# Two pair sums over states move from VectorE to POOL in a pipelined state-space and expert kernel

## What was changed

Both pair sums become instructions of POOL. The one of slots 8 to 11 stands in POOL's queue after the product of state 14, the one of slots 12 to 15 after the product of state 15 (and after the inversion of a norm of the middle stage, where there is one). VectorE keeps the quad sums and the totals; each quad waits for its own semaphore.

```diff
+        last_done = sem("last_done")
...
-            def sum_pairs(b, q):
-                a = 4 * q
-                dve.wait_ge(hC_done, b * NS + 4 * q + 4)
-                if q == 2:
-                    dve.wait_ge(quad_added[1], 16 * added(b))
-                nc.vector.tensor_tensor(hC[:, a:a + 2, 0:length(b)], hC[:, a:a + 2, 0:length(b)], hC[:, a + 2:a + 4, 0:length(b)], ALU.add).then_inc(quad_done, 1)
-
             def sum_quad(b, q):
                 a = 4 * q
-                dve.wait_ge(quad_done, 2 * added(b) + q - 3)
+                dve.wait_ge(quad_done if q == 2 else last_done, added(b))
...
-                    if n == 0 and middle is not None and middle >= PE_SUMMED:
-                        sum_pairs(middle, 2)
...
                     elif n == 0 and middle is not None:
                         sum_quad(middle, 2)
                         sum_total(middle, 2)
-                        sum_pairs(middle, 3)
                         sum_quad(middle, 3)
                         sum_total(middle, 3)
...
                     if n == 15 and middle is not None:
                         invert(3, middle)
+                    if n == 15 and scan is not None and scan >= PE_SUMMED:
+                        pool.wait_ge(hC_done, scan * NS + NS)
+                        nc.gpsimd.tensor_tensor(hC[:, 12:14, 0:length(scan)], hC[:, 12:14, 0:length(scan)],
+                                                hC[:, 14:16, 0:length(scan)], ALU.add).then_inc(last_done, 1)
+                    if n == 14 and scan is not None and scan >= PE_SUMMED:
+                        pool.wait_ge(hC_done, scan * NS + 12)
+                        pool.wait_ge(quad_added[1], 16 * added(scan))
+                        nc.gpsimd.tensor_tensor(hC[:, 8:10, 0:length(scan)], hC[:, 8:10, 0:length(scan)],
+                                                hC[:, 10:12, 0:length(scan)], ALU.add).then_inc(quad_done, 1)
```

## The program it belongs to

```python
def step(h, inp):
    dA_t, dBx_t, C_t = inp
    h = h * dA_t + dBx_t                     # 16 states n for each channel d
    y = jnp.einsum('bdn,bn->bd', h, C_t)     # sum over the 16 states
    return (h, y)
...
y = ys.transpose(1, 0, 2) + xc * D_param
y = y * jax.nn.silu(z)
return jnp.einsum('btd,ed->bte', y, out_proj_w)
```

## Where the time went without the edit

| | |
|---|---|
| Median of 3 runs | 514.2 us (513.58 to 520.03) |
| Profiled execution, its own time | 515.29 us |
| Its span | 513.5 us |
| Busy: PE, DVE, ACT, POOL | 443.1, 403.3, 410.3, 362.1 us |
| State product on POOL (L993), mean | 1216 ns, 144 times |
| Pair sums on VectorE (L760) | 10 over 1,024 columns, 4 over 512; median 1213 ns |
| Accumulating DMAs (L985), issue to landing | 5.1 to 8.6 us |

### Profiler output for the unedited kernel

The page is one execution under the profiler, slowest core; times in us unless marked ns, Lnnn a source line. Parts: engine busy times, 40 slices in busy tenths (PEclk is TensorE's granted clock), DMA queues, the critical chain, the costliest instruction groups (busy, mean ns, idle before and its releaser), DMA issues.

```text
span 513.5 us, 8093 instructions
## 1 busy us (share of the span) xinstructions
PE 443.1 (86%) x2549; PEld 339.3 (66%) x2549; DVE 403.3 (79%) x827; ACT 410.3 (80%) x787; POOL 362.1 (71%) x405
## 2 busy tenths in 40 slices
PE   0769688699799979998899889978998998999996
PEld 0545244346568866886578667966797687888885
DVE  2456897697998899989997999899989759866331
ACT  2499778487999879986999699869896978876673
POOL 3456886968699489966797599769976865765121
PEclk9999989899999999998999999999999999999999
DMA  7643232044036321735056506650543253050000
GB/s 235 208 173 159 110 138 82 4 163 164 2 70 179 142 105 29 196 114 179 4 163 165 184 2 165 167 185 3 133 114 103 34 127 107 26 81 1 22 11 10
DMA packets 20235, 54.69 MB, mean 107 GB/s; under 512 B 1985, under 2 KB 13809, under 8 KB 15073
## 3 DMA queue, kind: packets, MB, share of 16 engines
q1 hardware_dynamic: 16640, 41.60, 22.4%
q0 software_dynamic: 3552, 12.58, 12.5%
HBM read 39.24 MB, written 2.36 MB: 81 GB/s over the span
## 4 chain that ended last, share of the span: by engine, by line
PE 46%; ACT 23%; DVE 17%; issue 8%; POOL 4%; SPq 1%; DMA 1%; POOLq 0%; DVEq 0%; ACTq 0%
PE pO L476 13%; PE pH L466 10%; ACT dA L547 6%; PE pG L401 6%; PE pG L422 5%; PE pG L430 4%; DVE hs L865 3%; ACT hm L599 2%; PE pH L444 2%; DVE pBC L753 2%; ACT L547 2%; PE pBC L433 2%; ACT xn L554 2%; POOL hC L993 2%; ACT L680 2%
## 5 line engine op out<-in xcount | busy, mean ns | idle before, releaser
L993 POOL TENSOR_TENSOR hC<-hs,hC 128x512 f32<-128x512 f32 (+1 forms) x144 | 172.6, 1216 | 51.7 <-DVE hs L865 51.6
L865 DVE TENSOR_TENSOR_SCAN hs<-dA,pBC 128x512 f32<-128x512 f32 (+1 forms) x128 | 146.2, 1142 | 0.3
L476 PEld LDWEIGHTS pO<-m2w,hm 128*128 128x128 f32 x1024 | 122.2, 192 | 12.9 <-issue 11.2
L476 PE MATMUL pO<-m2w,hm 128*128 128x128 f32 x1024 | 127.3, 276 | 2.1 <-ACT ym L567 1.5
L466 PE MATMUL pH<-x3T,m1wp 128*128 128x512 f32 (+1 forms) x432 | 112.2, 395 | 10.1 <-ACT hm L599 10.1
L753 DVE TENSOR_TENSOR pBC<-u,pBC 128x512 f32<-128x512 f32 (+1 forms) x144 | 90.1, 627 | 29.3 <-PE pBC L433 29.1
L599 ACT ACTIVATE hm<-pH 128x512 f32<-128x512 f32 (+1 forms) x144 | 72.5, 548 | 29.7 <-PE pH L466 28.4
L466 PEld LDWEIGHTS pH<-x3T,m1wp 128*128 128x128 f32 x432 | 73.9, 191 | 29.6 <-ACT hm L599 12.6
L547 ACT ACTIVATE dA<-delta,negA 128x512 f32<-128x512 f32 (+1 forms) x144 | 84.5, 667 | 0.2
L433 PE MATMUL pBC<-bc,sel 96*128 96x512 bf16 (+1 forms) x144 | 52.7, 368 | 21.9 <-DVE hs L865 20.3
L973 POOL TENSOR_TENSOR xs<-xs,ym 128x512 f32<-128x512 f32 (+1 forms) x36 | 44.6, 1239 | 29.3 <-DVE ym L837 29.3
(11 more groups left out here) (109 smaller groups left out, 643.6 us busy)
## 6 DMA issues: line engine op xcount, KB each, us to landing
hC<-crows SPq DMA_DIRECT2D x28, 1024.0 KB, 4.6
hC<-hC POOLq DMA_DIRECT2D x10, 1024.0 KB, 6.9
hC<-crows SPq DMA_DIRECT2D x8, 512.0 KB, 3.8
hC<-hC POOLq DMA_DIRECT2D x4, 512.0 KB, 5.2
out<-xs SPq DMA_DIRECT2D x7, 256.0 KB, 5.3
hid<-in_moe_w SPq DMA_DIRECT2D x1, 1024.0 KB, 6.3
m2w<-in_moe_w SPq DMA_DIRECT2D x1, 1024.0 KB, 6.8
xs<-in_x SPq DMA_DIRECT2D x2, 256.0 KB, 3.2
```

The lines of the kernel that those rows point to most:

```text
L476: last = nc.tensor.matmul(tok(pO, j), hm[:, (e % 2) * FE + f, j * P:(j + 1) * P], m2w[:, e, f, :], start=(f == 0), stop=(f == FE - 1))
L865: nc.vector.tensor_tensor_scan(hs[:, n % R_H, 0:length(scan)], dA[:, n, 0:length(scan)], wide(B_bank(scan, n), scan), carry[:, n:n + 1] if ...
L993: nc.gpsimd.tensor_tensor(hC[:, n, 0:length(scan)], hs[:, n % R_H, 0:length(scan)], hC[:, n, 0:length(scan)], ALU.mult).then_inc(hC_done, 1)
```

## Timing with the edit

Run time went up by 1.3%.

The changed kernel takes 522.4 us (median of 4 runs, 519.64 to 525.86) against 514.22 before: ratio 1.0131, interval 1.0076 to 1.0186. It is slower by 1.3%; the forecast was 508, with a range of 501 to 518.

What follows compares the result with a forecast made beforehand. The seam's chain of waits through VectorE was taken to bound the kernel, with POOL capping the gain. Seven seams gave 7 to 8 us, 1 us was put back: 508 us, 8 in 10 between 501 and 518.

Steps and rivals of the forecast that it cites:

- The second pair sum lies on the chain, in one round both do: Seam between rounds: the second pair sum is a 1.15 us chain step; next round both lie on it, 1.31 and 1.15.
- the worth of VectorE's relief: Five full seams at 1.15 to 1.34 us and two half-length ones at about 0.6 give 7 to 8 us.
- TensorE's 1.66 us of idleness: TensorE idle for a scan in the seam; VectorE's time there is worth something, but not much beyond that.
- POOL needs 2.6 us for an add over 1,024 columns: Each POOL pair add, estimated from 1.29 us for 512 columns; two adds make 5.2 us a round.
- The adds fit into POOL's 6.5 us of idle time, POOL is just in time: In the seam, 5.2 us of adds fit POOL's idle time; POOL, free at 286.9, caps the gain at about 1.34 us.
- VectorE, 1.15 us earlier, hands over ysum: At the seam's end VectorE delivers ysum to POOL at 287.07, 1.15 us earlier than before.
- A loss only if POOL holds up products or waits for the DMA, 2.5 us in each of seven seams: POOL delays next-round state products or awaits the DMA ahead of state 15: about 532 us; slower by over 2%: 0.12.
- over 80%: Share of the span that POOL would be occupied, given as the ground for the strongest way to a loss.

## Review

### Why the prediction was wrong

The main cause: the two pair adds that POOL took over hold POOL for 2.40 us each. They, the state product behind them and POOL's add of the bias b2 now run under VectorE's sum tail (quad, total, quad, total at the seam between two rounds); VectorE's adds have both inputs in SBUF and wait inside their own length for the end of a POOL instruction that reads SBUF. From the first quad sum to the product of ysum, the tails of the five full rounds became 29.0 us in all instead of 25.4, though the second pair sum, 1.21 us in each, had gone from them; without POOL's adds they were 15.7. The kernel took 522.4 us, against 500.7 us when VectorE was relieved of the same adds and POOL was given nothing. Behind all five longer tails TensorE's granted clock fell (0.65 to 0.85 over 6 us), where it fell behind one before. With seven extra matmuls in TensorE's idle time of each full seam the clock stayed at 1.00, and the changed kernel was 3.65 us slower than the kernel before with the same matmuls, instead of 8.2: the rest, 3.6 to 4.5 us by the median taken for the kernel before, goes with the clock.

The points one by one:

- *The second pair sum lies on the chain, in one round both do.* This held, and was undervalued, as was the first pair sum, which stood ahead of a scan and so kept POOL's product and b2 add under the tail. With VectorE's two pair sums gone and nothing in their place on POOL, the kernel took 500.7 us, 2.7% less than before; the forecast had put the worth of VectorE's relief at 7 to 8 us and held that time beyond TensorE's 1.66 us of idleness was worth little.
- *POOL needs 2.6 us for an add over 1,024 columns.* It took 2.40.
- *The adds fit into POOL's 6.5 us of idle time, POOL is just in time.* As a sum of times this held, and POOL did not cap anything: in four of the five seams between full rounds POOL still waited about 1.35 us for ysum, in the other one 0.63. An extra 4.3 us in all went into waits of the first pair add for the accumulating DMA, up to 1.94 us in one seam.
- *VectorE, 1.15 us earlier, hands over ysum.* Here it failed. It took the lengths of VectorE's remaining adds as they were before, while POOL was filled up under them. In the five full seams the first quad, 0.68 us in three of them before, now took 0.68 to 2.56 us (0.97 or longer in four), and the second quad, 0.69 us in all before, now took 1.76 us in four and 1.22 in one. The wait for POOL's reads was put at nothing. At the seam near 230 us it made the tail 6.73 us instead of 5.06, though a pair sum of 1.21 us had gone from it. The trace of before had signs of it: the same quad of 512 columns took from 0.68 to 1.41 us, and the first total took 1.67 us with POOL's b2 add under it, against 0.75 in four of the five seams of the kernel without any pair sums. The longer length was read as its price; why one add had several lengths was not asked.
- *A loss only if POOL holds up products or waits for the DMA, 2.5 us in each of seven seams.* The delays came, but the loss was mainly another: POOL still stood waiting for ysum at every full seam. Holding POOL did cost, by the reads that it pushed under the tail: with zero fills in place of the two adds, about as long but reading nothing, the kernel took 515.3 us against 500.7 without either. POOL was busy 74% of the span, not over 80%; the forecast's own terms give an estimated 77% (362.1 us, five rounds of 5.2 and two of 2.6, in 508).
- *TensorE's clock* was left out of the sum. It stood at the lower level for part of the stretch behind one full seam before and behind all five after; the rounds behind them were 0.7 to 2.9 us longer than with the idle time filled.

The Trainium skill, page "SBUF — State Buffer", section "Who interferes with whom", says that a VectorE instruction with two SBUF inputs contends with a GpSimd instruction that reads SBUF, and not with one that only writes it. The traces agree on both: under POOL's add the quad took 2.56 us, under POOL's fill 0.68. The section "Summary: rules for kernel authors" of the same page adds that the second of the two to issue is fully blocked until the first finishes. The trace agrees: the quad that started 0.39 us behind POOL's add ended 0.55 us after it.

The Trainium skill, page "TensorE: Matmul & The Clock Gate", section "What's actually happening", gives two levels of the clock, 1.2 GHz when idle and 2.4 GHz when busy. The rows agree in direction: the granted clock was 0.65 to 0.85 in the 6 us behind idle times of 1.8 to 3.3 us, and 1.00 where that time was filled with matmuls. The idle length alone does not decide: in the kernel before, 1.67 us was followed by a fall, and 1.91 us in another seam was not.

What rests on measurement and what does not: that the relief is worth 2.7%, that POOL's reads and not its writes stretch VectorE's adds, and that moving POOL's b2 add from ahead of the ysum product to behind it is worth 1.5% of the changed kernel's time (513.6 us) was measured. With POOL held as long as by the adds but reading nothing, the kernel was at 515.3 us, so of the 4.0% that POOL's adds cost, 1.4% (some 0.7 to 2.1% by the intervals) are their own reads and 2.6% come from holding POOL. That these 2.6% are again VectorE's adds under displaced reads is read from the tails of that trace (24.6 us against 15.7); what a late fill cost in one seam (1.63 us) was not separated from it. The share of the clock, 3.6 to 4.5 of 8.2 us, rests on the two filled kernels and is uncertain by some 3.5 us in the medians; the traces bear it out in the length of the rounds; why the clock fell in one seam and not in another stays open.

### What to carry to other kernels

POOL's idle time next to VectorE is not free room: before moving an add there, ask which VectorE instructions with two SBUF inputs will run at the same moment, and put POOL's reads beside VectorE instructions that have an input in PSUM. When one instruction of an unchanged shape has lengths from 0.68 to 1.41 us in a trace, compare its end with the ends on POOL before taking either length as its price. A longer wait of TensorE can cost twice, once as idle time and once at the lower clock behind it; a handful of dead matmuls in the gap, in both kernels, shows roughly which share is which.

### What the runs showed of the hardware

- A blocked VectorE add of 512 columns ends 0.54 to 0.56 us after the POOL instruction that it met, and the profile counts all of it as busy; a wait for a semaphore (1.63 us for a fill) is marked as idle. POOL's product is stretched in the same way, 1.28 to 1.73 us.
- VectorE's drive product and scan, with one input in PSUM each, took 0.68 to 0.69 and 1.21 to 1.22 us at the seams with units of 512 tokens, before and after, while POOL's ysum product read beside them.
- POOL's fill of 2,048 columns took 1.81 us, its add of 1,024 columns 2.40, VectorE's 1.21.
- Seven extra matmuls in TensorE's idle time made the kernel before faster too, 515.13 to 511.75 us. In the traces the rounds whose clock had been 1.00 kept their length within 0.01 us, and the one whose clock had fallen went from 55.57 to 53.04 us.
